# Splitting GpSimd's gathers around its remainders, and a half tile laid out over 512 columns

## The diff under test

GpSimd's eight gathers of a step are issued four between `lo3` and `lo1` and four after `lo1`. They no longer wait for `layer2`: ScalarE copies the gathered tile to `x_late`, and `layer2` reads that copy. The half tile `raw16` is copied by four small transfers into `twice16`, 128 x 512, so that each half of the partitions holds all of it; ScalarE rounds all of that, VectorE subtracts in the lower half of the partitions, and two matmuls of 512 columns contract rounded part and remainder at once. `split_rest16` moves behind one more pair of VectorE operations. Besides, TensorE runs nine extra matmuls at the start (`keep_clock`), the last chunk's layer 1 accumulates in `z0_ps`, with the order of TensorE's tail changed to suit, and `wt2` is loaded at the end into a slot of `x_roll`.

```diff
             def gather(c, u, group, part):
                 made = settled(pool, group + 1)
                 freed = settled(pool, c - UNROLL + 1)
 
                 pool.wait_ge(ids_loaded, 32)
                 pool.wait_ge(rows_made, made)
-                wait(pool, h2x_ready, freed)
-                for g in range(GATHERS):
+                wait(pool, late_copied, freed)
+                for g in range(part * GATHERS // 2, (part + 1) * GATHERS // 2):
...
                 if not_first(c) and pool_makes_lo3(c - 1 if isinstance(c, int) else c):
                     lo3(c - 1)
-                lo1(c)
                 ahead = UNROLL - 1
-                if not isinstance(c, int) or c + ahead < CHUNKS:
+                more = not isinstance(c, int) or c + ahead < CHUNKS
+                if more:
                     if u == 1:
                         make_rows(group + 1)
-                    gather(c + ahead, (u + ahead) % UNROLL, group if u == 0 else group + 1)
+                    gather(c + ahead, (u + ahead) % UNROLL, group if u == 0 else group + 1, 0)
+                lo1(c)
+                if more:
+                    gather(c + ahead, (u + ahead) % UNROLL, group if u == 0 else group + 1, 1)
...
+        def double16(eng):
+
+            rows = P // 2
+            for copy in range(2):
+                for t in range(2):
+                    eng.dma_start(twice16[copy * rows:(copy + 1) * rows, t * PART:(t + 1) * PART],
+                                  raw16[t:P:2, :]).then_inc(twice16_ready, 16)
...
             def load_x(c, u):
...
                     load_base(c)
+                if reuses:
+                    sp.wait_ge(raw16_ready, made16)
+                    sp.wait_ge(lo16_ready, before)
+                    double16(sp)
                 for b in range(ROLLS):
...
-                wait(dve, lo16_ready, c)
+                wait(dve, twice16_ready, c * 64)
                 nc.vector.tensor_tensor(raw16[:, :], gathered[:, u, :], x_part16[:, s, :], ALU.mult
                                         ).then_inc(raw16_ready, 1)
 
             def split_rest16(c):
 
                 dve.wait_ge(hi16_ready, c + 1)
-                wait(dve, pairs16_used, c)
-                nc.vector.tensor_tensor(lo16[:, :], raw16[:, :], hi16[:, :], ALU.subtract).then_inc(lo16_ready, 1)
+                rows = slice(P // 2, P)
+                nc.vector.tensor_tensor(hi_lo16[rows, :], twice16[rows, :], hi_lo16[rows, :], ALU.subtract
+                                        ).then_inc(lo16_ready, 1)
...
-                nc.vector.tensor_tensor(h2x[:, u, :], u_ps[:, :], gathered[:, u, :], ALU.mult).then_inc(h2x_ready, 1)
+                nc.vector.tensor_tensor(h2x[:, u, :], u_ps[:, :], x_late[:, u % 2, :], ALU.mult).then_inc(h2x_ready, 1)
...
                 split_product(c, u, B0)
-                if not is_last(c):
-                    split_rest16(c + 1)
                 if not is_first(c):
                     rolled_once()
                 split_product(c, u, B1)
+                if not is_last(c):
+                    split_rest16(c + 1)
                 split_rest(c, B0)
...
             def layer0_pairs16(c):
 
                 pe.wait_ge(lo16_ready, c + 1)
-                for q in range(QUADS):
-                    cols = slice(q * PART, (q + 1) * PART)
-                    mm(z0_ps[:, cols], w16_sb[:, q, :], hi16[:, :], start=False, stop=False)
-                    last = mm(z0_ps[:, cols], w16_sb[:, q, :], lo16[:, :], start=False,
-                              stop=(q + 1) * PART % BANK == 0)
+                for half in range(2):
+                    last = mm(z0_ps[:, half * BANK:(half + 1) * BANK], w16_sb[:, half, :], hi_lo16[:, :],
+                              start=False, stop=True)
                 last.then_inc(pairs16_used, 1)
...
+            def keep_clock(count):
+
+                for _ in range(count):
+                    mm(z1_ps[:, 0:BANK], w0_sb[:, 0, :], w0_sb[:, :, :].rearrange("p r n -> p (r n)"),
+                       start=True, stop=True)
 
             pe.wait_ge(w0_ready, 1)
+            pe.wait_ge(x_stored[0], 32)
+            keep_clock(6)
             for k in range(PAIRS0):
                 layer0(0, 0, k)
-            pe.wait_ge(w16_ready, 1)
+            pe.wait_ge(w16_ready, 2)
             layer0_pairs16(0)
+            keep_clock(3)
...
+            def copy_late(c, u, group):
+
+                act.wait_ge(gather_done[u], (group + 1) * (16 * GATHERS))
+                wait(act, h2x_ready, c - 1)
+                nc.scalar.copy(x_late[:, u % 2, :], gathered[:, u, :]).then_inc(late_copied, 1)
...
             def round_pairs16(c):
 
-                act.wait_ge(raw16_ready, c + 1)
+                act.wait_ge(twice16_ready, (c + 1) * 64)
                 wait(act, pairs16_used, c)
-                nc.scalar.copy(hi16[:, :], raw16[:, :]).then_inc(hi16_ready, 1)
+                nc.scalar.copy(hi_lo16[:, :], twice16[:, :]).then_inc(hi16_ready, 1)
 
             def step(c, u, group):
                 if not_first(c):
                     copy_h0(c, u)
+                round_products(c, B0)
                 if not is_last(c):
                     round_pairs16(c + 1)
-                round_products(c, B0)
...
                 round_products(c, A1)
+                if not is_last(c):
+                    copy_late(c + 1, (u + 1) % UNROLL, group if u < UNROLL - 1 else group + 1)
                 round_products(c, B2)
```

More of the change, by code:

```diff
@@ L144, in build_tower @@
         w0_sb = sb("w0_sb", [P, ROLLS, P])
-        w16_sb = sb("w16_sb", [P, QUADS, P], F32R)
+        w16_sb = sb("w16_sb", [P, QUADS // 2, P], F32R)
         w1_sb = sb("w1_sb", [P, WHOLE1 * PAIR, P])
@@ L157, in build_tower @@
         wt1b_sb = sb("wt1b_sb", [P, TOP1])
-        wt2_sb = sb("wt2_sb", [P, M1, TOP2])
         wt3_sb = sb("wt3_sb", [P, M2])
@@ L168, in build_tower @@
         gathered = sb("gathered", [P, UNROLL, PART])
+        x_late = sb("x_late", [P, 2, PART])
         x_part16 = sb("x_part16", [P, 2, PART])
@@ L173, in build_tower @@
         raw16 = sb("raw16", [P, PART])
-        hi16 = sb("hi16", [P, PART], F32R)
-        lo16 = sb("lo16", [P, PART], F32R)
+        twice16 = sb("twice16", [P, BANK])
+        hi_lo16 = sb("hi_lo16", [P, BANK], F32R)
         prod = sb("prod", [P, RING, PAIR, CHUNK])
@@ L188, in build_tower @@
         early = h_roll[:, 1, :, :].rearrange("p a (t n) -> p (a t) n", n=P)
-        w0_swap, w16_raw, w16_swap, w16_rest = [early[:, 4 * k:4 * (k + 1), :] for k in range(4)]
+        w0_swap, w16_raw, w16_swap, w16_rest = [
+            early[:, 4 * k:4 * k + n, :] for k, n in enumerate((ROLLS, QUADS // 2, QUADS // 2, QUADS // 2))]
         w1_raw = early[:, 16:16 + SPLIT1 * PAIR, :]
@@ L197, in build_tower @@
         mlp2 = x_roll[:, 0, 0:M2, :]
+        wt2_sb = x_roll[:, 0, M2, :].rearrange("p (k n) -> p k n", n=TOP2)
         y_sb = direct[:, 0, 0:BANK]
@@ L204, in build_tower, with z1_of @@
         mlp_ps = psum("mlp_ps", 2 * BANK)
-        mlp_banks = [t[:, k * BANK:(k + 1) * BANK] for t in (z0_ps, mlp_ps, z1_ps) for k in range(2)]
+        mlp_banks = [t[:, k * BANK:(k + 1) * BANK] for t in (z1_ps, mlp_ps, z0_ps) for k in range(2)]
+        def z1_of(c):
+            return z0_ps if is_last(c) else z1_ps
         ids_loaded = sem("ids_loaded")
@@ L224, in build_tower @@
         w16_rest_ready = sem("w16_rest_ready")
-        w16_rest_placed = sem("w16_rest_placed")
         w16_ready = sem("w16_ready")
@@ L236, in build_tower @@
         lo16_ready = sem("lo16_ready")
+        twice16_ready = sem("twice16_ready")
         pairs16_used = sem("pairs16_used")
@@ L244, in build_tower @@
         lo1_ready = sem("lo1_ready")
+        late_copied = sem("late_copied")
         h0_copied = sem("h0_copied")
@@ L319, in make_rows, with gather @@
                                         ALU.add).then_inc(rows_made, 1)
-            def gather(c, u, group):
+            def gather(c, u, group, part):
                 made = settled(pool, group + 1)
@@ L358, in step @@
                     lo3(c - 1)
-                lo1(c)
                 ahead = UNROLL - 1
-                if not isinstance(c, int) or c + ahead < CHUNKS:
+                more = not isinstance(c, int) or c + ahead < CHUNKS
+                if more:
                     if u == 1:
                         make_rows(group + 1)
-                    gather(c + ahead, (u + ahead) % UNROLL, group if u == 0 else group + 1)
+                    gather(c + ahead, (u + ahead) % UNROLL, group if u == 0 else group + 1, 0)
+                lo1(c)
+                if more:
+                    gather(c + ahead, (u + ahead) % UNROLL, group if u == 0 else group + 1, 1)
             make_rows(0)
             for c in range(UNROLL - 1):
-                gather(c, c, 0)
+                for part in range(2):
+                    gather(c, c, 0, part)
             over_chunks(pool, step)
@@ L404, in load_x @@
```

(88 more changed lines are left out.)

## The computation

```python
e = jnp.stack([tbl_f[ids[:, f]] for f in range(32)], axis=1)      # (1024, 32, 32)
h = x = e
for i, (W, b) in enumerate(zip(Ws, bs)):                          # 128, 128 and 1 outputs
    z = jnp.einsum('bhd,bmd,ohm->bod', h, x, W.reshape(O, H, F))
    z = jax.nn.relu(z + b[None, :, None])
    if i < n_layers - 1:
        h, direct = z[:, :O // 2, :], z[:, O // 2:, :]
    else:
        direct = z
    directs.append(direct)
z = jnp.sum(jnp.concatenate(directs, axis=1), axis=-1)
h = jnp.concatenate([z, dense_ctx], axis=1)
h = jnp.maximum(h @ W_top1 + b_top1, 0.0)
h = jnp.maximum(h @ W_top2 + b_top2, 0.0)
y = h @ W_top3
```

## Baseline

| | |
|---|---|
| median of 3 runs | 1219.24 us (1217.71 to 1222.34) |
| the profiled execution's own time | 1219.3 us |
| its span | 1217.3 us |
| TensorE busy | 1120.3 us (92%) |
| VectorE busy | 1055.8 us (87%) |
| GpSimd busy | 717.5 us (59%) |
| ScalarE busy | 579.5 us (48%) |
| mean granted TensorE clock | 0.983 |

### Its profile

The page is one execution under the profiler, slowest core; times in us unless marked ns, Lnnn a source line. Parts: engine busy times, 40 slices in busy tenths (PEclk is TensorE's granted clock), DMA queues, the critical chain, the costliest instruction groups (busy, mean ns, idle before and its releaser), DMA issues.

```text
span 1217.3 us, 11479 instructions
## 1 busy us (share of the span) xinstructions
PE 1120.3 (92%) x3736; PEld 682.4 (56%) x3736; DVE 1055.8 (87%) x573; ACT 579.5 (48%) x477; POOL 717.5 (59%) x333
## 2 busy tenths in 40 slices
PE   0699989999999999999999999899999999999998
PEld 0356655655555555565565656556565555656655
DVE  1689987998898989899898989889899898999973
ACT  0344554554555445455444545545445554544534
POOL 6277665667766666766566686656676665663110
PEclk9899998999999999999999999999999999999999
DMA  7555553455454435555344555434554543354200
GB/s 231 175 156 156 130 137 105 117 134 155 136 146 107 137 94 155 141 143 148 107 128 109 155 138 145 134 103 119 136 155 129 148 125 110 112 152 126 54 1 0
DMA packets 63414, 154.95 MB, mean 127 GB/s; under 512 B 12753, under 2 KB 29394, under 8 KB 63394
## 3 DMA queue, kind: packets, MB, share of 16 engines
q1 hardware_dynamic: 52594, 147.05, 42.2%
q0 software_dynamic: 8192, 4.21, 2.4%
q10 hardware_dynamic: 2608, 3.44, 0.9%
HBM read 95.79 MB, written 8.39 MB: 86 GB/s over the span
## 4 chain that ended last, share of the span: by engine, by line
DVE 36%; issue 23%; POOL 21%; PE 12%; DMA 5%; SPq 1%; DVEq 1%; ACT 0%; POOLq 0%; ACTq 0%
POOL gathered L330 15%; DVE prod L476 12%; DVE raw L531 11%; PE z_ps L635 11%; DVE prod_lo L537 7%; POOL prod_lo L350 6%; DMA x_roll<-x_dram 3%; DVE raw L502 3%; DVE top_a L551 1%; DVE lo L509 1%; DVE h2x L544 1%; PE mlp_ps L635 1%; POOL prod_lo L341 1%; DMA x_base<-x_dram 1%; DMA gathered<-in_table,rows_sb 0%
## 5 line engine op out<-in xcount | busy, mean ns | idle before, releaser
L635 PE MATMUL z_ps<-prod,w_sb 128*128 128x512 f32 x1280 | 582.0, 599 | 49.9 <-DVE prod L489 27.5
L330 POOL DMA_INDIRECT gathered<-in_table,rows_sb x256 | 431.8, 1687 | 96.3 <-issue 72.2
L531 DVE TENSOR_TENSOR raw<-h_roll,x_roll 128x2048 f32<-128x2048 f32 x160 | 363.1, 2285 | 81.5 <-POOL prod_lo L350 80.2
L872 ACT CAST prod_hi<-raw 128x2048 fp32r<-128x2048 f32 x160 | 304.9, 1906 | 257.6 <-DVE raw L531 253.0
L635 PEld LDWEIGHTS z_ps<-prod,w_sb 128*128 128x128 f32 x1280 | 244.1, 192 | 318.5 <-issue 306.3
L341 POOL TENSOR_TENSOR prod_lo<-raw,prod_hi 128x2048 fp32r<-128x2048 f32 x32 | 146.7, 4585 | 335.4 <-DVE prod_lo L537 290.2
L476 DVE TENSOR_TENSOR prod<-mlp_ps,x_roll 128x2048 f32<-128x2048 f32 x124 | 281.0, 2284 | 17.1 <-DMA x_roll<-x_dram 6.8
L635 PE MATMUL z_ps<-prod_hi,w_hi 128*128 128x512 f32 x648 | 245.3, 459 | 43.5 <-POOL prod_lo L350 41.4
L537 DVE TENSOR_TENSOR prod_lo<-raw,prod_hi 128x2048 fp32r<-128x2048 f32 x98 | 223.6, 2283 | 0.0
L635 PE MATMUL z_ps<-prod_lo,w_hi 128*128 128x512 f32 x648 | 209.3, 404 | 0.0
L635 PE MATMUL z_ps<-prod_hi,w_lo 128*128 128x512 f32 x648 | 209.1, 403 | 0.0
(11 more groups left out here) (61 smaller groups left out, 371.6 us busy)
## 6 DMA issues: line engine op xcount, KB each, us to landing
x_roll<-x_dram SPq DMA_DIRECT2D x128, 512.0 KB, 4.8
x_base<-x_dram SPq DMA_DIRECT2D x32, 512.0 KB, 3.6
h_roll<-h_roll SPq DMA_DIRECT2D x32, 448.0 KB, 4.5
h_roll<-h_roll SPq DMA_DIRECT2D x32, 384.0 KB, 5.4
h_roll<-h_roll SPq DMA_DIRECT2D x32, 320.0 KB, 6.0
x_dram<-gathered SPq DMA_DIRECT2D x64, 128.0 KB, 1.7
h_roll<-h_roll SPq DMA_DIRECT2D x32, 192.0 KB, 7.2
gathered<-in_table,rows_sb POOLq DMA_INDIRECT x256
```

Of the source, the lines that this page charges most:

```text
L330: nc.gpsimd.indirect_dma_start(gathered[:, u, g * DIM:(g + 1) * DIM], None, table, bass.IndirectOffsetOnAxis(ap=rows_sb[:, col:col + 1], a ...
L531: nc.vector.tensor_tensor(raw[:, RAW_SLOT[r], :, :], hs, xs, ALU.mult).then_inc(raw_ready, 1)
L635: return nc.tensor.matmul(*args, **kw)
L872: nc.scalar.copy(prod_hi[:, SPLIT_SLOT[r], :, :], raw[:, RAW_SLOT[r], :, :]).then_inc(hi_ready, 1)
```

## Forecast, written ahead of the run

TensorE's work was taken as the floor: about 1098 us plus some 35 us of start and tail, 1133 us. Granting about 60 of the possible 85 us gave 1158 us, range 1128 to 1195.

## Timing with the edit

Change in run time: -7.3%.

The kernel after the change takes 1129.63 us (median of 4 runs, 1128.61 to 1131.81) against 1218.47 us before; the ratio is 0.927, with a 95% interval of 0.9242 to 0.9297. The profiled execution has a span of 1130.0 us and a mean granted TensorE clock of 0.994 (before: 1217.3 us and 0.983). One of the ten executions of the kernel with the copy to `x_late` alone took 2942.09 us, far outside of all the others, and is left out of that run's ratio.

What follows compares the result with a forecast made beforehand.

Steps and rivals of the forecast that it cites:

- The mechanism: In the loop, four gathers fill GpSimd's wait before its first remainder; the second then runs under two PSUM-reading products.
- both of VectorE's losses: In the loop: about 80 us of stalls ahead of a product, and 46 us of raw16 products slowed by the remainder.
- the discount: On the whole gain: about 60 of the possible 85 us granted, since a remainder would now and then still come late.
- The long gather: On GpSimd: one gather took 6.49 us while VectorE ran back to back; four such slots are tight in either gap.
- TensorE as the floor: Over the whole run: about 1098 us of TensorE work plus some 35 us of start and tail without it, 1133 us.
- The half tile's matmuls: On TensorE, 1.36 us a chunk: half the columns leave about 0.7, so 32 chunks save some 22 us.
- The small transfers were charged nothing: Four transfers and the cast they feed have three VectorE operations, some 7 us, to hide in, so no cost.

## Looking back

### Why the time fell by more than forecast

The main cause is the place of the gathers. GpSimd issued eight gathers in a row and came late to its second remainder (`lo3`), which VectorE needs before it can write its next split product (`raw<-h_roll`); TensorE then ran dry (33.3 us of waits for that remainder between 200 and 1100 us). Issued four and four on either side of the first remainder (`lo1`), with nothing else but the copy that frees their buffer and `wt2` loaded at the end, they bring the kernel from 1218.5 to 1140.9 us. The copy without the new place gives nothing (1217.8 us), and the whole change with the gathers put back into one row takes 1190.6 us against 1129.6.

- **The mechanism held.** The forecast said that four gathers would fill the time in which GpSimd waited for its first remainder, that the second would then run under the two products that read PSUM, and that both of VectorE's losses would go. In a chunk from the middle of the trace the remainder starts 0.2 us after the first of those products; before, it was 3.1 to 3.4 us, or some 6.0 us where a long gather came first. VectorE's idle time ahead of its split products falls from 81.5 to 2.2 us, and the mean raw16 product, which had shared its time with the remainder, from 1.78 to 0.51 us between 230 and 1080 us.
- **The step that missed is the discount.** The forecast gave the change 60 of 85 us, because one gather had taken 6.49 us, so that four of them were tight in either gap and a remainder would now and then still be late. The measured gain is 88.8 us, and 1129.6 us lies close to the lower end of the forecast's range (1128 to 1195). No gather takes longer than 2.90 us between 230 and 1080 us now, and in that chunk GpSimd waits 2.37 us ahead of the first remainder and 3.85 us ahead of the second. The long gather was taken for a standing price of running beside VectorE. It was one of the kernel before: there it came in about half of the chunks, and such a chunk took 36.7 to 36.9 us instead of mostly 34.3. It was gone with the gathers moved alone, and also with the whole change and the gathers in one row.
- **TensorE as the floor held, but the sum for it was near partly by luck.** The forecast put the floor at 1133 us, 1098 us of work and 35 us of start and tail; the time is 1129.6. Between 230 and 530 us TensorE is busy for 300.00 us, where it was for 283.26. But the work was put too high: it started from TensorE's 1120.3 busy us as if they were fixed, and with the gathers moved alone, all eight matmuls kept, they were 1094.0. The whole change has 1090.4 us, of which 12.7 us are the nine extra matmuls at the start, and another 39.6 us of the span without TensorE.
- **The half tile's matmuls were sized too favourably.** Half the columns were to leave 0.7 of 1.36 us, 22 us over the run. They leave 0.88 us, for some 0.4 us come with the first matmul of the group, by eight as by two. With the gathers already split, a chunk becomes 0.47 us shorter (32.98 to 32.51 us for the ordinary ones), an estimated 15 us over 31 chunks; from the first `h2x` to the last the measured time falls by 13.8 us (1012.2 to 998.4).
- **The small transfers were charged nothing, and that holds only in the loop.** There no wait of TensorE for their result appears. At the start TensorE waits 11.2 us for it, in two waits of 7.6 and 3.6 us; the first four transfers are issued from 32.4 us on, and the cast that reads them starts at 41.9. Not all of that is lost, as TensorE waited there before too: with the gathers moved alone, 9.5 us for a product of VectorE. TensorE's second layer-1 tile of the first chunk starts at 64.06 us in that kernel, at 68.57 us with the whole change less the nine extra matmuls, and at 69.56 us with all of it. So the start gives back some 4.5 to 5.5 us, in which a lower granted clock has a part (0.83 and 0.86 between 30 and 80 us, against 0.90). On top of the split gathers the rest of the change is worth 11.3 us of the measured medians (9.5 us of the spans); the new order of the last chunk is in that and wasn't run by itself.
- **The granted clock rose with it,** an effect that the forecast didn't have. In the loop it went from 0.97 to 0.99 to 1.00, and the float32 matmuls were busy for 570.8 us instead of 582.0; how much of that the clock gave wasn't separated. In the kernel before it fell behind waits of TensorE: at 587.26 us TensorE had stood 2.52 us for the second remainder, and the granted clock from 588 to 596 us was 0.79. It isn't bought by the extra matmuls at the start: without them the loop's clock is 1.00 too. Nor did it take a full TensorE: with the gathers put back into one row TensorE was busy for 285.79 of 300 us, and the loop's clock was 1.00.

That the gathers' place was what held the remainder back is shown by moving them alone, and by putting them back. That one long gather made each 5 us stall is read from the traces, where the two come together 15 times in 16 (14 in 18 with the copy to `x_late` alone; each of the other times the raw16 product took 5.0 to 5.4 us instead), and wasn't tried by itself.

### What to carry to other kernels

When an engine holds both short work that others wait for and long work that nobody waits for yet, look at where it idles: work that can be issued early belongs into that gap, in a share that fits, and the buffer it writes may first have to be freed by a cheap copy. Then look for the next floor: here TensorE was full as soon as the waits were gone, and from there on what two matmuls saved against eight (0.48 us a chunk) came off the chunk (0.47 us). A single slow instruction in a trace is a reason to look at how often it comes and in which order of work, before it is charged to the order that will replace it.

### What the runs showed of the hardware that wasn't expected

A gather alone takes 0.94 us on GpSimd's row; beside VectorE's products with two operands in SBUF it mostly takes 1.90, one for each VectorE operation. In about half of the chunks of the kernel before one took 6.49 us, always the second of its row and to within some 10 ns (7.1 us with the copy to `x_late` alone). It vanished both when the gathers were split and when the rest of the change was made and the row of eight stayed. Why it comes at all, and why in some chunks only, stays open.

The raw16 product has both operands in SBUF and takes 0.41 to 0.45 us alone; started while GpSimd's remainder runs, it ends some 0.3 us after the remainder: it took 3.0 to 3.5 us where that happened in the kernel before, and 2.1 to 3.2 us with the whole change and the gathers in one row, both between 500 and 900 us. The products that read one operand from PSUM take the same 2.29 us beside that remainder. The Trainium skill (SBUF — State Buffer, Who interferes with whom) says that a VectorE instruction with at most one input in SBUF, outside the two-port modes, doesn't contend with GpSimd. The Trainium skill (SBUF — State Buffer, Summary: rules for kernel authors) says that one with two inputs there, issued second beside a GpSimd instruction that reads SBUF, is blocked until that one is done. The traces agree on both, with the 2.29 us of the one and the 0.3 us behind the remainder's end of the other.
